# A local transformer in a software pipeline: another order of the blocks on every engine, and gelu's table loaded by itself

## The diff under test

On each of the four compute engines the blocks of `step` stand in another order, and some run with another age. On TensorE k's transposes end a step (of `at(1)`) where they began the next (of `at(2)`), the gate's projection comes first, the mask's matmul is a block of its own ahead of v's projection, and q's projection comes ahead of k's. On ScalarE gelu and its table load are separate blocks: `gelu_set` ahead of v's copy, `gelu` at the end of the step, and `exp_set` in the next one behind `k_halo`; k's square goes ahead of the exponential, oT's copy ahead of kb's. On VectorE `maximum`, `ffn_normal`, `hidden` and `ffn_moments` close a step where they stood in the next one; `ffn_normal` is now ahead of the subtraction. On GpSimd `k_normal`, `x_low`, `q_sine` and `p_normal` work on units one older and come first, so that the order in which they follow each other from step to step stays nearly the same; `x_low` goes ahead of `q_sine`. The blocks behind the loop, for the last units, are adapted (cut here; beside the blocks that cross the loop's end, only the table loads stand apart and the mask's matmul goes ahead of the waits of the scores).

```diff
--- before.py
+++ after.py
@@ -1131,17 +1131,18 @@
                                                 rd1[:, t % 2, :].unsqueeze(2).broadcast_to([P, NH, NM]), ALU.mult).then_inc(d_n, 1)
 
                     def step(at):
+                        run(k_normal, at(2))
+                        run(low_and_tables, at(0))
+                        run(x_low, first_half(at(0)))
+                        run(q_sine, at(1))
+                        run(p_normal, at(3))
                         run(q_normal, at(1))
                         run(k_sine, at(1))
-                        run(k_normal, at(1))
-                        run(low_and_tables, at(0))
-                        run(q_sine, at(0))
-                        run(x_low, first_half(at(-1)))
-                        run(p_normal, at(2))
                     pipeline(step, -1, N_UNITS)
 
...
 
                 @block.scalar
                 def _(act):
@@ -1153,6 +1154,10 @@
                                                         bias=par[0:FROWS[k], u.layer, B_GATE + k:B_GATE + k + 1])
                         last.then_inc(f2_gelu, 1)
 
+                    def gelu_set(u):
+                        nc.scalar.preload_act_table_set("gelu_and_others")
+
+                    def exp_set(u):
                         nc.scalar.preload_act_table_set("natural_log_exp_and_others")
 
                     def w_high_part(u):
@@ -1274,32 +1279,36 @@
                         nc.scalar.copy(p1T[:, t % 2, :, :], psum[:, 2 * 512:4 * 512].rearrange("p (n c) -> p n c", n=PAIRS)).then_inc(d_pT, 1)
 
                     def step(at):
-                        run(gelu, tile(at(8)))
-                        run(w_high_part, at(0))
                         run(k_halo, at(1))
+                        run(exp_set, tile(at(8)))
                         run(q_square, at(0))
+                        run(k_square, at(0))
                         run(exponent, at(2))
-                        run(k_square, at(0))
                         run(x_high, first_half(at(-1)))
                         run(q_copy, at(1))
                         run(xn_copy, tile(at(7)))
                         run(p_copy, at(3))
+                        run(o_copy, at(4))
                         run(k_copy, at(1))
+                        run(qk_root, at(0))
+                        run(gelu_set, tile(at(7)))
+                        run(v_copy, at(0))
                         run(ffn_root, tile(at(6)))
-                        run(o_copy, at(4))
-                        run(qk_root, at(0))
-                        run(v_copy, at(0))
+                        run(gelu, tile(at(7)))
+                        run(w_high_part, at(-1))
                     y_copy()
                     pipeline(step, -1, 1)
                     y_fold_copy()
                     pipeline(step, 1, N_UNITS)
 
...
 
                 @block.vector
                 def _(dve):
@@ -1489,39 +1498,37 @@
                         last.then_inc(fin_add, 1)
 
                     def step(at):
-                        run(maximum, at(2))
-                        run(hidden, tile(at(8)))
-                        run(ffn_moments, tile(at(6)))
+                        run(subtract, at(2))
+                        run(ffn_add, tile(at(8)))
                         run(ffn_aggregate, tile(at(6)))
-                        run(subtract, at(2))
-                        run(ffn_normal, tile(at(7)))
-                        run(ffn_variance, tile(at(6)))
-                        run(ffn_add, tile(at(8)))
                         run(q_rotate, at(0))
                         run(squares, at(0))
                         run(denominators, at(2))
+                        run(guard, at(0))
+                        run(ffn_variance, tile(at(6)))
+                        run(reciprocals, at(2))
+                        run(k_rotate, at(0))
                         run(attention_add, tile(at(5)))
-                        run(reciprocals, at(2))
-                        run(guard, at(0))
-                        run(k_rotate, at(0))
                         newton(at(0), tile(at(6)))
+                        run(maximum, at(1))
+                        run(ffn_normal, tile(at(6)))
+                        run(hidden, tile(at(7)))
+                        run(ffn_moments, tile(at(5)))
                     pipeline(step, -1, N_UNITS)
 
...
 
                 @block.tensor
                 def _(pe):
@@ -1557,12 +1564,13 @@
                         after(pe, pT_ready, min(u.g + 4, N_UNITS - 1))
                         up(u, bX, FF, f2_gate)
 
+                    def mask_in(u):
+                        after(pe, sub_done, u.g - 1)
+                        nc.tensor.matmul(bS[:, :], identb[:, :], mask[:, 0 if u.t == HALO_TILES else 1, :], start=True, stop=True)
+
                     def scores(u):
-
                         after(pe, qb_ready, u.g)
                         after(pe, kb_ready, u.g)
-                        after(pe, sub_done, u.g - 1)
-                        nc.tensor.matmul(bS[:, :], identb[:, :], mask[:, 0 if u.t == HALO_TILES else 1, :], start=True, stop=True)
                         for c in range(UP):
                             for w in range(WINS):
                                 i = ((c // 2 * 2 + w // 2) * 2 + c % 2) * 2 * WIN
@@ -1712,35 +1720,37 @@
                         last.then_inc(fin_mm, 1)
 
                     def step(at):
-                        run(k_turn, at(2))
+                        run(gate, tile(at(8)))
+                        run(mask_in, at(2))
                         run(v_project, at(1))
-                        run(gate, tile(at(8)))
                         run(scores, at(2))
                         run(value, tile(at(8)))
                         run(x_turn, tile(at(6)))
+                        run(q_project, at(0))
                         run(k_project, at(0))
-                        run(q_project, at(0))
                         run(ffn_out, tile(at(8)))
                         run(p_turn, at(3))
                         run(xn_turn, tile(at(7)))
                         run(q_turn, at(1))
                         run(weighted, at(4))
                         run(project_out, at(5))
+                        run(k_turn, at(1))
                     y_turn()
                     pipeline(step, -1, 1)
                     y_folds()
                     pipeline(step, 1, N_UNITS)
 
...
 
 # ---- launch: each core has its batch's tokens and its slab's; its output is the slab, of which it owns the end ----
 _SHARED = ["L0_attn_Wqkv", "L0_attn_bqkv", "L0_attn_Wout", "L0_attn_bout", "L0_ffn_Wqkv", "L0_ffn_q_scale", "L0_ffn_k_scale",
```

More of the change, by code:

```diff
@@ L1133, in step @@
                     def step(at):
+                        run(k_normal, at(2))
[3 more added lines that the diff above has]
+                        run(p_normal, at(3))
                         run(q_normal, at(1))
                         run(k_sine, at(1))
-                        run(k_normal, at(1))
-                        run(low_and_tables, at(0))
-                        run(q_sine, at(0))
-                        run(x_low, first_half(at(-1)))
-                        run(p_normal, at(2))
                     pipeline(step, -1, N_UNITS)
-                    k_sine(unit(61)); q_normal(unit(61)); k_normal(unit(61)); p_normal(unit(60)); own_normal(0); own_normal(1)
-                    p_normal(unit(61)); own_normal(2); own_normal(3); own_normal(4)
+                    k_normal(unit(60)); q_sine(unit(61)); p_normal(unit(59)); k_sine(unit(61)); q_normal(unit(61))
+                    k_normal(unit(61)); p_normal(unit(60)); own_normal(0); own_normal(1); p_normal(unit(61)); own_normal(2)
+                    own_normal(3); own_normal(4)
                 @block.scalar
@@ L1297, in _ @@
                     k_halo(unit(61)); o_copy(unit(58)); exponent(unit(60)); q_copy(unit(61)); xn_copy(unit(55))
-                    p_copy(unit(59)); own_exponent(0); k_copy(unit(61)); gelu(unit(55)); p_copy(unit(60)); o_copy(unit(59))
-                    exponent(unit(61)); own_exponent(1); own_p_copy(0); ffn_root(unit(57)); o_copy(unit(60)); own_exponent(2)
-                    own_p_copy(1); xn_copy(unit(57)); p_copy(unit(61)); own_exponent(3); gelu(unit(57)); own_p_copy(2)
+                    p_copy(unit(59)); own_exponent(0); k_copy(unit(61)); gelu_set(unit(55)); gelu(unit(55))
+                    exp_set(unit(55)); p_copy(unit(60)); o_copy(unit(59)); exponent(unit(61)); own_exponent(1)
+                    own_p_copy(0); ffn_root(unit(57)); o_copy(unit(60)); own_exponent(2); own_p_copy(1); xn_copy(unit(57))
+                    p_copy(unit(61)); own_exponent(3); gelu_set(unit(57)); gelu(unit(57)); exp_set(unit(57)); own_p_copy(2)
                     ffn_root(unit(59)); o_copy(unit(61)); own_exponent(4); xn_copy(unit(59)); own_p_copy(3)
-                    ffn_root(unit(61)); gelu(unit(59)); xn_copy(unit(61)); own_p_copy(4); gelu(unit(61))
```

(37 more changed lines are left out.)

## The computation

```python
x = hidden; xn = layernorm(x)                     # (2, 2048, 128)
out = x + landmark_attention(xn) + ffn_stack(xn)

def ffn_stack(x):                                 # 6 layers, 16 heads of 64
    for i in range(6):
        t = shift_tokens(x)
        q, k, v = split(t @ Wqkv[i])              # 128 -> 3 * 1024
        q, k = l2norm(q) * q_scale[i], l2norm(k) * k_scale[i]
        q, k = rotary(q), rotary(k)               # with a scale by position
        sim = q @ [k of this and the previous window of 32] * 8
        attn = softmax(where(mask, -max, sim))
        x = (attn @ v) @ Wo[i] + x
        t = layernorm(shift_tokens(x)) * g[i] + b[i]
        a, gate = split(t @ W1[i] + b1[i])        # 128 -> 2 * 341
        x = (a * gelu(gate)) @ W2[i] + b2[i] + x
    return x
```

## Where the time went without the edit

| what | value |
| --- | --- |
| time, median of 3 | 702.18 us |
| profiled execution, span of its slowest core | 702.4 us (all cores 693.1 to 702.4) |
| mean granted TensorE clock, core of that span | 0.966 |
| TensorE matmul busy | 649.8 us (93%) |
| VectorE busy | 581.3 us (83%) |
| ScalarE busy | 538.9 us (77%) |
| GpSimd busy | 465.5 us (66%) |
| 300 to 450 us: TensorE, VectorE, ScalarE, GpSimd busy | 146.96, 136.12, 135.64, 121.83 us of 150 |
| share of the chain that ended last | PE 66%, ACT 4%, DVE 4%, issue 4% |

### Profiler output for the unedited kernel

How to read it: one execution, slowest core, us unless ns; L and a number is a source line. 1 busy time by engine, 2 the same in 40 slices (tenths; PEclk the granted TensorE clock), 3 DMA queues, 4 the chain that set the end, 5 groups by cost and what they waited for, 6 DMA issues and landing times.

```text
span 702.4 us, 27001 instructions; the slowest of 8 cores (693.1 to 702.4 us)
## 1 busy us (share of the span) xinstructions
PE 649.8 (93%) x10297; PEld 527.1 (75%) x10297; DVE 581.3 (83%) x1486; ACT 538.9 (77%) x1170; POOL 465.5 (66%) x467
## 2 busy tenths in 40 slices
PE   3699998789999999999999999999999999999897
PEld 1367797467778877888888888888788887778686
DVE  5657274689998999999999898998899999999984
ACT  2614533567788999889998899988899888888765
POOL 2493000688876888888888788887788866666331
PEclk9858998699999999999999999999999999999999
DMA  7520001132343222342224422253322422222200
GB/s 186 94 94 2 3 4 59 35 108 75 89 125 91 79 77 63 112 132 77 78 63 125 119 77 77 62 153 92 81 74 63 122 63 62 62 63 62 62 6 16
DMA packets 42352, 54.22 MB, mean 77 GB/s; under 512 B 13044, under 2 KB 19954, under 8 KB 42226
## 3 DMA queue, kind: packets, MB, share of 16 engines
q1 hardware_dynamic: 42226, 52.50, 27.4%
HBM read 19.64 MB, written 0.33 MB: 28 GB/s over the span
## 4 chain that ended last, share of the span: by engine, by line
PE 66%; issue 4%; ACT 4%; DVE 4%; POOL 1%; ACTq 0%; DVEq 0%; POOLq 0%
PE psum L1662 9%; PE psum L1649 8%; PE psum L1571 7%; PE psum L1531 6%; PE psum L1540 6%; PE psum L1533 5%; PE psum L1532 5%; PE psum L1609 3%; PE psum L1547 3%; PE psum L1632 3%; PE psum L1621 3%; PE psum L1565 2%; PE psum L1702 1%; PE psum L1626 1%; DVE ss L1398 1%
## 5 line engine op out<-in xcount | busy, mean ns | idle before, releaser
L1328 DVE TENSOR_TENSOR rc<-psum,tab 128x512 f32<-128x512 f32 x124 | 85.7, 691 | 22.0 <-ACT sq L1181 10.6
L1110 POOL TENSOR_TENSOR rc<-rc,rs 128x512 f32<-128x512 f32 x62 | 79.3, 1279 | 35.3 <-DVE rs L1328 35.3
L1076 POOL TENSOR_TENSOR qkn<-rc,r 128x512 f32<-128x512 f32 x62 | 64.7, 1043 | 53.0 <-DVE r L1452 53.0
L1531 PE MATMUL psum<-wqkv_hi,xs_hi 128*128 128x512 f32 x186 | 86.2, 464 | 6.1 <-DVE rs L1328 4.7
L1328 DVE TENSOR_TENSOR rs<-psum,tab 128x512 f32<-128x512 f32 x124 | 84.4, 681 | 0.0
L1082 POOL TENSOR_TENSOR rc<-rc,rs 128x512 f32<-128x512 f32 x62 | 79.6, 1284 | 0.3 <-DVE rs L1328 0.3
L1124 POOL TENSOR_TENSOR e<-e,rden 128x512 f32<-128x512 f32 x62 | 64.6, 1043 | 22.8 <-DVE rden L1419 22.8
L1533 PE MATMUL psum<-wqkv_hi,xs_lo 128*128 128x512 f32 x186 | 75.2, 405 | 0.0
L1398 DVE TENSOR_REDUCE ss<-sq 128x16 f32<-128x1024 f32 x62 | 75.0, 1210 | 0.0
L1532 PE MATMUL psum<-wqkv_lo,xs_hi 128*128 128x512 f32 x186 | 74.7, 402 | 0.0
L1218 ACT COPY pT<-psum 64x512 f32<-64x512 f32 x124 | 71.9, 580 | 0.7
(11 more groups left out here) (213 smaller groups left out, 1701.7 us busy)
## 6 DMA issues: line engine op xcount, KB each, us to landing
v<-vtok SPq DMA_DIRECT2D x186, 128.0 KB, 2.4
stage<-in_L_ffn_Wqkv SPq DMA_DIRECT2D x36, 256.0 KB, 3.5
v<-vtok SPq DMA_DIRECT2D x124, 64.0 KB, 2.0
wo_sb<-in_L_ffn_Wo SPq DMA_DIRECT2D x6, 512.0 KB, 5.4
w_sb<-in_L_ffn_W SPq DMA_DIRECT2D x6, 341.0 KB, 4.7
xtok<-in_hidden SPq DMA_DIRECT2D x1, 768.0 KB, 7.9
consts<-in_constants SPq DMA_DIRECT2D x1, 768.0 KB, 13.2
w_sb<-in_L_ffn_W SPq DMA_DIRECT2D x6, 128.0 KB
```

The costliest lines, as they stand in the source:

```text
L1110: nc.gpsimd.tensor_tensor(whole, whole, rs[:, u.half, 0, :, :, :].rearrange("p h f d -> p (h f d)"), ALU.add)\
L1328: last = nc.vector.tensor_tensor(out, by_head, tab[:, u.layer % 2, i, u.t:u.t + 1, :].rearrange("p t (f d) -> p t f d", f=2) .broadcast_to ...
L1531: nc.tensor.matmul(out_bank, xs_hi[:, u.slot, :], wqkv_hi[:, lb, c], start=True, stop=False)
```

## Timing with the edit

Change in run time: -3.6%.

| | before | after |
| --- | --- | --- |
| the two fastest executions | 700.82, 702.18 us | 675.62, 676.29 us |
| ratio, 95% interval | | 0.964, 0.960 to 0.968 |
| profiled execution, span of the slowest core | 702.4 us | 673.8 us |
| all cores of it | 693.1 to 702.4 us | 669.9 to 673.8 us |
| 300 to 450 us: TensorE, VectorE, ScalarE, GpSimd busy, of 150 | 146.96, 136.12, 135.64, 121.83 | 147.52, 141.59, 144.11, 127.16 |

The change makes the kernel 3.6% faster, some 25 us. The ratio and not the median of the four executions after, 699.51 us, tells this, since in two of them (722.73 and 744.65 us) the cores of one die show a lower granted clock, 0.83 to 0.90 for 0.98.

The account below looks back on a forecast made before the run. The prediction took a ring of four nearly full engines as the bound, with VectorE's idle time limiting the gain. Half its gelu wait, 0.4 us a tile over about 30 tiles, is 12 us: 702 - 12 = 690 us, range 678 to 703.

Parts of the forecast that it names:

- four engines wait for one another in a ring: Main loop: four nearly full engines wait for each other, none alone sets the pace; a tile lasts 17.23 us.
- the gains don't add up: Main loop: gains of the separate moves lie on the same ring, so they cannot simply be summed; no size given.
- Half of VectorE's wait back: VectorE's wait for gelu, 0.87 us a tile: half returns, 0.4 us a tile, 12 us over about 30 tiles.
- No more than about 0.9 us a tile: Main loop: no reordering can give more per tile before VectorE is full; VectorE idles 0.87 us a tile for gelu.
- xn's normalization ahead of the subtraction, for 0.3 us a tile: VectorE: removes most of the 5.8 us in 300 for which xn's transpose's weight load waited, 0.3 us a tile.
- The copy of oT into the wait for k's transposes: ScalarE: oT's copy fills its wait for k's transposes, 12.4 us in 300; no separate gain given.
- The mask's matmul out of the gap before it: TensorE: the mask's matmul leaves the gap in which TensorE waits for kb; no separate gain given.
- q ahead of k, so that the wait before q's square goes: TensorE projects q first, ending ScalarE's wait for the projection it squares, 14.8 us in 300; no separate gain given.
- The ends of the program stay as they are: Before and after the full loop: no change in time was expected.
- oT's copy ahead of kb's holds the scores up where ScalarE is full: ScalarE's gelu step: kb comes 0.6 us later, delaying scores, maximum, subtraction and exponential; a counter-effect.
- the feared 717 us: Strongest opposite case: late kb loses 0.5 us a tile, 15 us over 30 tiles; slower by over 2% had chance 0.08.
- the table ahead of v's copy makes q's projection wait for its bank: ScalarE and TensorE: loading gelu's table before v's copy delays q's projection; a counter-effect without a size.

## Review

### Why the prediction was right in direction and too small in size

The prediction: 690 us, range 678 to 703, by half of VectorE's wait for gelu coming back, 0.4 us on each of 30 tiles. The two fastest executions after took 675.62 and 676.29 us beside 700.82 and 702.18 before, just below that range; the ratio 0.964 (0.960 to 0.968) is about 25 us where 12 were forecast. A gain of over 2% had a chance of 0.42, a change within 2% one of 0.50.

**The main cause.** TensorE set the length of a tile through three waits that the other engines laid on it: at ffn_out, the feed-forward's last matmul, for gelu on ScalarE and the product `hidden` on VectorE (0.49 us a tile), at the mask's matmul for kb, ScalarE's copy of k's transposes (0.25), and at the transpose of the normalized xn (0.25). The change takes all three away, 0.99 us of a tile of 17.24, so that a tile in which ScalarE has no weights to cast is TensorE's own work, 16.24 us. The other 4.2 us of the 25 lie ahead of the first tile. It isn't one move that does it: seven moves of blocks in the kernel before gave the whole gain (ratio 0.9638, tile 16.27 us): the mask's matmul ahead of v's projection, xn's normalization ahead of the softmax's subtraction, the copy of oT (the attention's output) ahead of kb's, q projected ahead of k, the guard of the sums of squares ahead of the attention's addition and the reciprocals, ffn_root (the root of the feed-forward's layer norm) behind v's copy, k's square ahead of the exponential. The first three of them gave 0.9892, the next two alone 0.9981. That the waits belong to closed loops rests on these runs: a move that ends one wait gives back less than its gap, or nothing, as another grows.

- **That four engines wait for one another in a ring and none alone sets the pace: right before the change, not after it.** In a tile without casts the chain after the change is TensorE's alone.
- **That the gains don't add up: right, but in both directions.** The mask's matmul ahead alone gave 1.0012; its 0.25 us came back as longer waits at xn's transpose and at k's projection. q projected first and the guard ahead gave 0.2% alone and 1.7% on top of three others, so that five moves gave 2.8%, more than the 1.65% that their parts gave in sum (three of them one by one, two as a pair). ffn_root behind v's copy made the kernel slower (0.9723 to 0.9783), until k's square went ahead of the exponential (0.9638).
- **Half of VectorE's wait back, 0.4 us a tile: this term was mis-sized, and taken from the wrong engine.** The half had no working behind it. The tile fell by 1.00 us without casts and 0.56 with them; from the first tile to the last it was 20.4 us over 30 intervals, 0.68 each. VectorE's wait for gelu fell from 15.1 to 4.9 us in 300, two thirds and not half, but what the tile lost is to be read from TensorE's starts.
- **No more than about 0.9 us a tile, as VectorE is then full: missed.** 1.00 us was reached, and VectorE wasn't full: it was busy 141.59 us of 150. Only its wait for gelu was counted as room, but before the change it stood idle 150 - 136.12 = 13.88 us of 150, or 1.6 us a tile. The floor was TensorE's, 17.24 - 0.99 us, to be read from the starts of its matmuls in the old trace.
- **The four moves that it names.** xn's normalization ahead of the subtraction, for 0.3 us a tile: right, with it alone the tile fell by 0.27 us without casts and 0.13 with them. The copy of oT into the wait for k's transposes: right, that wait fell from 12.4 to 1.0 us in 300. The mask's matmul out of the gap before it: the gap went, but alone this gave nothing. q ahead of k, so that the wait before q's square goes: it fell from 14.8 to 5.6 us; together with the guard but without the other moves this made the tile 0.11 us longer.
- **The ends of the program stay as they are: half right.** Behind the last x transpose both kernels take 15.1 us; the first one came 4.2 us earlier on the mean of the cores, which the sum lacked. The two moves of q's projection and the guard alone brought it 3.1 us earlier.
- **That oT's copy ahead of kb's holds the scores up where ScalarE is full: right, but small.** With that move alone tiles with casts grew by 0.11 us while the others fell by 0.39. After the whole change tiles with casts are 0.44 us longer than the others, and the scores wait for kb in them; the feared 717 us would have needed 0.5 us lost on every tile.
- **That the table ahead of v's copy makes q's projection wait for its bank: not so, though that wait exists.** With q first and the guard ahead alone, and the table in its old place, q's projection waited 0.33 us in nearly every tile for v's copy, which frees the bank. After the whole change it waits so only twice, 2.1 us in all, and never between 300 and 600 us. The table's place helps instead: with the gate and the mask ahead, v is projected later, and the load runs while ScalarE would wait for it. With gelu loading its own table in the changed kernel, the tile grew from 16.24 to 16.94 us and the ratio went to 0.990: 2.6% of the 3.6 hang on that line. That it pairs with the new place of the gate is argued and not shown, since no run moved the gate alone: the seven moves, with the old places of gate and table and the mask already ahead, reach the same 0.9638.

What stays open: how the 0.44 us in tiles with casts divides between the cast and oT's copy, which of the moves of q's projection and the guard brings the first tile forward and how, and which of the seven moves could be left out.

### What to carry to other kernels

In a software pipeline over several full engines, find the closed loops first: follow the chain that ended last for one whole period, write down where TensorE's starts are further apart than its work, and what each gap waits for. The period less those gaps is the floor (here 17.24 - 0.99 us, and 16.24 was reached), and a block moved off one loop may bring only the distance to the next: 0.61 us of subtraction moved away gave 0.27, the mask nothing. So test moves together as well: a single one that measures nothing, or even costs, may pay with the rest. A table load belongs where its engine would wait anyway; here its place was worth 0.70 us a tile. And look ahead of the first period too, where two of the moves were worth 3 us.

### What the runs showed of the hardware

- A wait on TensorE cost more here than its gap. The mask's matmul stood 0.08 us behind the end of v's projection but then took 0.38 us until the next start, for 0.21 in an unbroken stream; ffn_out took 0.91 for 0.67. Of the 0.99 us lost in a tile the gaps named "issue" are 0.39.
- A table load took 1.28 us and held ScalarE up for little more: the activation ahead of it ended at 579.31, the load ran from 579.33 to 580.61 and v's copy started at 580.63. The Trainium skill, page "ScalarE: Activation LUTs", section "What ACT_TABLE_LOAD costs", has the same 1283 ns for the load but adds some 1380 ns of drain to each switch. No such drain shows here, where 1.32 us passed from the activation's end to the copy's start; the measurement decides.
- In the kernel before, the tile's period repeats to within 0.01 us (17.23 or 17.24 in nearly every tile of core 3), so a single trace tells moves apart that the total time, with intervals of some 0.1 to 0.4% to either side, could not.
